# Row sums of the keys in bf16, and the first level of the next batch set elsewhere in a step

### Which function is being tuned?

```python
# x, ctx: (8, 256, 1024) f32. First of four residual layers:
xn = layernorm(x)
k = 154                                        # of C = 256 channels
mask = top_k(moveaxis(ctx, 1, 2), k)           # per batch and position: 1.0 for the 154 largest of 256
crucial, sub = mask * xn, (1 - mask) * xn
maps = max and scaled mean over channels of crucial, and of sub
A1, A2 = sigmoid(relu(batch_norm(conv1d(maps of crucial)))), ...(conv1d(maps of sub))
x = x + crucial * A1 + sub * A2
# then: a low-rank feed-forward, an attention over ctx, and a routed feed-forward, each on layernorm(x)
```

### What was edited?

Where the keys' sums and the first level stand, and in what type they are summed.

The product that sums the keys over a batch's channels reads the high 16 bits of each f32 word as bf16, against a bf16 column of ones. On TensorE the sums of the next batch and the turns of its first half stand ahead of the proof of batch b-2, not behind it. On VectorE the first level of the next batch is set after the third steering of batch b-1, ahead of the features, not behind the last pass.

```diff
+        ones16 = sb("ones16", [P, 1], BF16, scope)
...
+            pool.memset(ones16[:, :], 1.0).then_inc(const_ready, 1)
...
             def sum_keys(b):
...
                 for c in range(DC):
                     for h in range(CH):
-                        last = pe.matmul(mom_ps[b % 2][:, c:c + 1], c_in[b % 2][h][:, c * P:(c + 1) * P], ones[:, 0:1],
-                                         start=(h == 0), stop=(h == CH - 1))
+                        high = c_in[b % 2][h][:, c * P:(c + 1) * P].bitcast(BF16).rearrange("p (n k) -> p n k", k=2)[:, :, 1]
+                        last = pe.matmul(mom_ps[b % 2][:, c:c + 1], high, ones16[:, :], start=(h == 0), stop=(h == CH - 1))
...
             def step(b):                      # TensorE
-                if real(b - 2):
-                    prove(b - 2)
                 if real(b + 1):
                     sum_keys(b + 1)
                     turn_keys(b + 1, (0, 1))
+                if real(b - 2):
+                    prove(b - 2)
...
                 if real(p):                   # VectorE
                     steer_by(p, 2)
                 weights(1)
+                if real(b + 1):
+                    first_aim(b + 1)
                 if real(q):
...
                     features(q)
...
                 if real(p):
                     steer_by(p, 3)
                     last_pass(p)
-                if real(b + 1):
-                    first_aim(b + 1)
                 if real(p):
                     put_away(p)
```

More of the change, by code:

```diff
@@ L333, in _ @@
             pool.memset(half_power[:, :], 0.5).then_inc(const_ready, 1)
+            pool.memset(ones16[:, :], 1.0).then_inc(const_ready, 1)
             for k in range(7):
                 pool.memset(order[:, :, k:k + 1], k + 1.0).then_inc(const_ready, 1)
-            pool.wait_ge(const_ready, 12)
+            pool.wait_ge(const_ready, 13)
             pool.affine_select(out=ident[:, :], in_=ident[:, :], compare_op=ALU.not_equal, fill=1.0, base=0,
@@ L389, in _ @@
         def _(pe):
-            pe.wait_ge(const_ready, 14)
+            pe.wait_ge(const_ready, 15)
             def turn_weights(n):
@@ L518, in make_band @@
                 dve.wait_ge(taps_in, 16)
-                dve.wait_ge(const_ready, 14)
+                dve.wait_ge(const_ready, 15)
                 for t in range(TAPS):
```

### What does the profiler show before the change?

One profiled execution on the slowest core, in us unless ns is written; L12 is line 12 of the kernel. 1 busy time (PEld: TensorE's weight loads), 2 busy tenths in 40 slices (PEclk: granted clock), 3 DMA queues, 4 the chain that ended last, 5 costly groups with the idle time before them and its releaser, 6 DMA issues.

```text
span 747.0 us, 10727 instructions
## 1 busy us (share of the span) xinstructions
PE 558.1 (75%) x3378; PEld 402.3 (54%) x3378; DVE 519.9 (70%) x1572; ACT 404.7 (54%) x1025; POOL 192.4 (26%) x264
## 2 busy tenths in 40 slices
PE   5465955975934523251546999999999999999997
PEld 5465955975933523241333656665656555656543
DVE  2647779979889984452637788787787777766542
ACT  4578778788695235633516555456565465342210
POOL 1011225215224200111202523233242232522110
PEclk9755555555555555555978999999999999999999
DMA  8119230330100005366165677785958759574421
GB/s 304 65 39 164 81 114 1 114 113 4 55 1 1 1 1 197 65 190 169 28 175 94 155 172 168 165 170 125 212 120 197 150 134 170 126 129 86 78 63 57
DMA packets 165588, 83.19 MB, mean 111 GB/s; under 512 B 153856, under 2 KB 153856, under 8 KB 165520
## 3 DMA queue, kind: packets, MB, share of 16 engines
q1 hardware_dynamic: 165376, 81.89, 44.8%
q10 hardware_dynamic: 144, 0.52, 0.2%
HBM read 40.45 MB, written 8.39 MB: 65 GB/s over the span
## 4 chain that ended last, share of the span: by engine, by line
PE 44%; DVE 8%; ACT 5%; DMA 2%; issue 1%; SPq 1%; POOL 0%; DVEq 0%; ACTq 0%; POOLq 0%
PE bank L781 34%; PE f_small L781 3%; PE l_small L781 2%; DVE resid L1300 2%; DVE turned_ps L1295 2%; ACT gate L1149 2%; PE turned_ps L1058 2%; PE q_small L781 1%; DMA b_in<-in_L_ffn_W_base_dram 1%; DMA q_c_in<-in_ctx_dram 1%; DVE resid L1219 1%; ACT turned_ps L828 1%; DVE base_lo L1306 1%; ACT base_hi L1156 1%; ACT nl_hr L831 1%
## 5 line engine op out<-in xcount | busy, mean ns | idle before, releaser
L263 ACT ACTIVATE compared<-keys,lower 128x256 bf16<-128x256 f32 x256 | 126.2, 503 | 28.9 <-DVE lower L588 18.3
L781 PE MATMUL bank<-base_hi,nf_hi 128*128 128x512 f16 x256 | 97.1, 379 | 2.6 <-DVE resid L1219 2.6
L781 PE MATMUL bank<-base_lo,nf_hi 128*128 128x512 f16 x256 | 97.0, 379 | 0.0
L781 PE MATMUL bank<-base_hi,nf_lo 128*128 128x512 f16 x256 | 97.0, 379 | 0.0
L419 PE MATMUL aim_ps<-ones,c_in 128*128 128x1 f32 x224 | 48.7, 352 | 16.6 <-DVE lower L562 11.3
L439 PE MATMUL sums_ps<-ones,xn 128*128 128x1 f32 x256 | 55.0, 349 | 7.2 <-DVEq L658 4.5
L439 PEld LDWEIGHTS sums_ps<-ones,xn 128*128 128x128 f32 x256 | 55.5, 333 | 7.5 <-issue 7.5
L1219 DVE SCALAR_TENSOR_TENSOR resid<-bank,resid 128x512 f32<-128x512 f32 x64 | 41.4, 681 | 24.9 <-PE bank L781 24.9
L419 PEld LDWEIGHTS aim_ps<-ones,c_in 128*128 128x128 f32 x224 | 48.5, 332 | 17.4 <-issue 17.4
L1025 POOL TENSOR_TENSOR resid<-resid,bias_bc 128x1024 f32<-128x1024 f32 x16 | 37.7, 2358 | 67.3 <-ACT nf_hr L831 67.3
L1149 ACT ACTIVATE gate<-mask,coef,dcoef 128x128 f32<-128x128 uint8 x128 | 51.0, 488 | 5.3 <-PE turned_ps L1058 4.5
(11 more groups left out here) (223 smaller groups left out, 1633.1 us busy)
## 6 DMA issues: line engine op xcount, KB each, us to landing
x_in<-in_x_dram SPq DMA_DIRECT2D x16, 512.0 KB, 4.3
resid<-in_x_dram SPq DMA_DIRECT2D x16, 512.0 KB, 3.9
q_c_in<-in_ctx_dram SPq DMA_DIRECT2D x16, 512.0 KB, 4.8
out_dram<-resid SPq DMA_DIRECT2D x16, 512.0 KB, 3.6
c_in<-in_ctx_dram SPq DMA_DIRECT2D x15, 512.0 KB, 6.4
b_in<-in_L_ffn_W_base_dram SPq DMA_DIRECT2D x8, 512.0 KB, 5.3
c_in<-in_ctx_dram ACTq DMA_DIRECT2D x1, 512.0 KB, 4.7
cruc<-in_L_ffn_A_dram SPq DMA_DIRECT2D x1, 512.0 KB, 8.7
```

Source lines behind the costliest of these rows:

```text
L263: last = act.activation(compared[b % 2][:, u, :], keys[b % 3][:, u, :], ACT.Sign, bias=lower[b % 3][:, u:u + 1], accum_out=signs[b % 3][:, ...
L781: last = pe.matmul(acc, w, m, start=(first and n == 0), stop=(final and n == len(pairs) - 1))
```

### How fast was the old version?

| What | Before |
|---|---|
| Median of three runs | 750.56 us |
| Profiled execution, its own time | 748.81 us |
| Its span | 747.0 us |
| Mean granted TensorE clock | 0.789 |
| TensorE products busy | 558.1 us (75%) |
| VectorE busy | 519.9 us (70%) |
| ScalarE busy | 404.7 us (54%) |
| GpSimd busy | 192.4 us (26%) |
| Sums of keys, line 419: 224 products, 128x1 | 48.7 us, mean 352 ns |
| Sums of xn, line 439: 256 products, 128x1 | 55.0 us, mean 349 ns |
| f16 weight load 128x128, line 781 | mean 98 ns |
| Counting activation, line 263, 128x256 | mean 503 ns, and 196 ns to read its sum |

### Did it help?

Run time went down by 2.7%.

The kernel takes 728.77 us (727.59 to 730.18), against 749.84 us for the kernel before in the same comparison: a ratio of 0.9725, 95% interval 0.9693 to 0.9757, or 21.1 us less. That lies 1.2 us under the lower end of the range that was given.

A forecast was written before the change was run, and what follows sets the result against it. The prediction took VectorE to bound the channel stage, so only its waits could be won. About 9 us by the end of the second step plus about 4 us later make 13 us, giving 738 us, between 730 and 747.

The forecast's parts named there:

- only VectorE's waits could be won: Channel stage, until about 262 us: VectorE waits 17.3 us for counts, 11.5 us for turned weights; only part of each can go.
- a block of sums would still take 3 to 6 us: TensorE's sums of a batch's keys: 32 products, 6.96 us in f32, were estimated at 3 to 6 us in bf16.
- the first weights would come 2 us earlier: First step: the first block of sums lies ahead of weights that VectorE waits for; about 2 us come off.
- the early level of batch 1 would let ScalarE count under the bands: First two steps: aimed about 10 us earlier than 40.10 us; together with the sums about 9 us by the second step's end.
- later steps would gain about 4 us: Steps after the second: about 4 us more from waits for counts, where the order proof, sums, turns made TensorE late.
- the proof behind the sums could eat the gain: Third step onward: if batch 3's keys, awaited until 72.65 us, come no earlier, it ends at 754 us; slower had chance 0.06.

### Why the direction was right and the size wrong

The main cause of the 21.1 us is the price of the sums. A block of sums of one batch's keys held TensorE for 6.82 us in f32 and for 0.43 us in bf16. With the sums in bf16 and nothing moved the kernel took 735.28 us against 749.89 us, 14.6 us less. The second cause is the level of batch 1, set ahead of the two bands (tables that VectorE makes of the convolution's taps) in the first step: alone it gave 740.29 us, 9.6 us less, and both together 730.72 us. The remaining moves (the sums ahead of the proof, the other levels early) take it to 728.77 us, a difference that the intervals don't resolve.

- **That only VectorE's waits could be won: right for the most part.** Its waits for counts fell from 17.3 to 8.4 us and those for turned weights from 11.5 to 1.6 us, 18.8 us of a channel stage that ends 21.5 us sooner. But its busy time there fell too, from 219.9 to 217.4 us with the same operations, and the prediction had put that at nothing; the section on the hardware has an example.
- **That a block of sums would still take 3 to 6 us: wrong, and the step that failed first.** It took 0.43 us. The estimate took 32 records for 32 products, while an f32 product leaves two records and there are 16; and it took the mean duration of an f16 weight load, 98 ns, for the distance from one to the next. The records of loads overlap: in the new block one lasts 104 ns (the median), and the products follow each other every 27 ns. The Trainium skill, page "TensorE: Matmul & The Clock Gate", section "Weight-path perf modes — Fast Weight Load (FWL) and DoubleRow", says that weights of 128 columns that are not FP32 are loaded in four chunks in parallel, also with a step of up to 1,024 elements between columns. The trace is in keeping with that at the step of two elements that the high halves have, with 27 ns from load to load, about a quarter of a record; that the chunks are the cause no run here shows.
- **That the first weights would come 2 us earlier: right in kind, too small.** VectorE took them up at 17.59 us in place of 23.07, 5.5 us earlier, because the block ahead of them shrank by 6.4 us.
- **That the early level of batch 1 would let ScalarE count under the bands, for 9 us in all by the end of the second step: right, too small.** The level was set at 24.85 us in place of 40.10, and the second step's last operations came 12.35 us earlier: about 9.9 us less waiting for turned weights, of which 4.8 us in the second step, and 2.4 us less for counts. The waits that remain there, 2.02 and 2.22 us, are those of VectorE for four counting passes in a row, as was forecast.
- **That later steps would gain about 4 us, from waits for counts, since the order on TensorE (proof of an ended search, sums and turns of the next batch's keys) made it late: the mechanism was right, the term too small.** They gained 9.1 us. In the kernel before, TensorE went without a pause from the proof at 131.45 us to the turned keys at 150.60 us, ScalarE waited 7.48 us for them, and VectorE then 3.8 us for its counts (3.11 and 0.73 us). That comes near the 4 us of the forecast. Two things came on top: a wait of 2.7 us for counts in the third step ended as well, which it did in every kernel whose first two steps were shorter by 7 us or more, and VectorE's operations took 2.4 us less. The late TensorE is mended by either part of the change. Short sums do it in the old order: with bf16 for batches 3 to 7 only, the kernel took 743.46 us against 749.24 us for the kernel before, and ScalarE's wait was 0.28 us. The new order does it in f32: with the moves alone that wait was 1.85 us. With the early level of batch 1, the old order, and f32 for batches 3 to 7 the kernel took 736.67 us, against 730.72 us with all sums in bf16, and the wait was back at 7.61 us.
- **That the proof behind the sums could eat the gain: it did not happen, because two conditions changed.** The keys of batch 3 were there at 54.65 us in place of 72.65, as the loads ahead of them wait for the early steps (their own load was issued at 49.08 us in place of 67.22), and the sums are short; TensorE then waited 0.32 us for what the proof reads, and VectorE waited 0.8 us for proofs in the whole channel stage. The danger was real with f32 sums: the moves alone made VectorE wait 15.8 us for proofs, and took 743.65 us, which is more than the 740.29 us of the early level of batch 1 alone.

The step that failed is thus the price of a block of sums, taken as 3 to 6 us and measured as 0.43 us: the first weights came 3.5 us earlier than forecast by it, about as much as the 3.4 us by which the first two steps gained more than 9 us. The other 5.1 us of the shortfall lie in the later steps, in the wait in the third step and in VectorE's shorter operations, which came on top of the forecast term; that split is read from the traces.

### What carries over to other kernels?

Price a run of small TensorE products by the distance from its first start to the next instruction's start, divided by the products in the source, and not by the mean duration of a record or by the number of records. A reduction that only aims a search can be done on the high halves of f32 words in place, if exact steps follow; here that cut a block from 6.82 to 0.43 us. Before a wait is moved on an in-order engine, see how long the work is that it now stands behind: the same move cost VectorE 15.8 us of waits with long blocks and 0.8 us with short ones.

### What did the runs show of the hardware?

- A product with 128 columns of weights and a single moving column took 426 ns in f32 and 27 ns in bf16, about sixteen times less. The Trainium skill, page "FP8 and Floating Point Precision", section "TensorE Precision Notes", says that a true FP32 product takes four passes; the factor here is about four times that, and no run takes the rest apart. The bf16 block lasted 0.57 us both at 12.70 us, where the granted clock was 1.0 (2.4 GHz), and at 54.65 us, where it was 0.5 (1.2 GHz). The f32 block of the kernel before took 6.96 us both at 12.66 us (clock 1.0) and at 40.47 us (0.5). So the higher clock of the first two steps (a mean of 1.00 from 12 us on after the change, 0.67 before it) is not what shortened the sums. The clock row of the page after the change (tenths of full speed, slices of 18.1 us) has 9 in the first slice and 5 in the fourth:

```profile
PEclk9995555555555565557689999999999999999999
```

- GpSimd held VectorE up. In the step that begins at 179.58 us of the kernel before, VectorE's comparison of 128x56 elements took 0.87 us while GpSimd normalised 128x1024 elements; in the matching step of the kernel after, GpSimd was done earlier and it took 0.22 us. The timelines of GpSimd and VectorE before, then of both after:

```profile
183.08 2.38 POOL L363 TENSOR_SCALAR xn<-x_in,rstd_x,shift 128x1024 f32<-128x1024 f32 x2
```

```profile
184.65 0.87 DVE L620 TENSOR_TENSOR steps_down<-near 128x56 f32<-128x56 f32 x1
```

```profile
163.18 2.37 POOL L365 TENSOR_SCALAR xn<-x_in,rstd_x,shift 128x1024 f32<-128x1024 f32 x2 [3.22 <-DVE shut L612]
```

```profile
165.76 0.22 DVE L623 TENSOR_TENSOR steps_down<-near 128x56 f32<-128x56 f32 x1
```

Before, the comparison ended as GpSimd's work ended (about 185.5 us). The Trainium skill, page "SBUF — State Buffer", section "Who interferes with whom", says that a VectorE operation with two inputs in SBUF and a GpSimd operation that reads SBUF exclude each other, and that the later one waits; the trace agrees, with 0.87 us against 0.22. A part of the later steps' gain is this change of meeting: some 0.65 us in this step, and 4.5 against 3.0 us for the eight such comparisons of the channel stage. VectorE's whole busy time between the first and the last time that it puts keys away was 168.0 to 168.7 us in the three kernels whose later steps have f32 sums behind the proof, and 165.0 to 166.1 us in the five others, so that short sums and the new order each shorten it. Why the two engines then meet less often stays open.
